# Causal linear attention over 32-row column blocks, with parity copies of the queries, later loads of two weight chunks, and small steps kept in PSUM

### What does this kernel compute?

```python
def phi(x): return softplus(x) + 1e-6
x = x + cross_attention(layernorm(x), ctx)          # 16 heads of 64, 257 keys
# causal linear attention, 16 heads of 16, over 32 positions
xn = layernorm(x)
q, k, v = phi(xn @ Wq.T), phi(xn @ Wk.T), xn @ Wv.T
num[t] = sum(s <= t) (q[t] . k[s]) v[s];  den[t] = sum(s <= t) q[t] . k[s] + 1e-6
x = x + (num / den) @ Wo.T
# 8 routed experts (top 2 of a softmax) of 352 and a shared one of 704, all computed
xn = layernorm(x)
x = x + sum_e combine[e] * ((silu(xn @ wg[e]) * (xn @ wu[e])) @ wd[e]) + shared(xn)
```

### Which lines change?

The features are processed by halves of 128 (queries and keys of one half together) instead of all queries and then all keys. Softplus becomes max(z, log(1 + exp(min(z, 40))) + 1e-6). A matmul now takes one block of 32 features, which holds two heads, on 32 rows of TensorE; so each half needs only two masked copies of the queries, one for even and one for odd heads (`qp`, by `parity`), in place of eight. Score matmuls are 16 a half with 64 columns, in place of 4 with 256. TensorE computes the numerators of both halves back to back, and its `keep_warm` counts there are lower in two places and gone in one. GpSimd no longer makes query copies. ScalarE does two pieces of chunk 3 (`high(3, 0)`, `high(3, 1)`) before and after the guess of the layernorm's root, two pieces of chunk 5 between the first SiLUs, and the pieces after that about one place earlier. The loads of chunks 6 and 7 wait for the numerators instead of the cross attention. Intermediate values of the router and of the three inverse roots are in PSUM instead of SBUF.

```diff
-HIGH_AFTER = {1: ((5, 1), (5, 2)), 2: ((6, 0), (6, 1)), 3: ((6, 2), (7, 0)), 4: ((7, 1), (7, 2)),
-              5: ((8, 0), (8, 1)), 6: ((8, 2), (9, 0)), 7: ((9, 1), (9, 2))}
-WARM = {"start": 9, "norm": 8, "features": 7, "mask": 1, "halves": 1, "divide": 3, "copy": 2, "center": 4}
-QX_BY = {"vector": ((0, 4), (4, 8)), "scalar": ((7, 8), (2, 4)), "pool": ((4, 7), (0, 2))}
-QX_COUNT = {"vector": (1, 2), "scalar": (1, 3), "pool": (1, 2)}
+HIGH_AFTER = {1: ((6, 0),), 2: ((6, 1), (6, 2)), 3: ((7, 0), (7, 1)), 4: ((7, 2), (8, 0)),
+              5: ((8, 1), (8, 2)), 6: ((9, 0), (9, 1)), 7: ((9, 2),)}
+WARM = {"start": 9, "norm": 8, "features": 3, "mask": 1, "divide": 2, "copy": 2, "center": 4}
+SOFT_CAP = 40.0
...
-        O_BANK, LIN_BANK, V_BANK = 1, (6, 3), 7
-        SC_BANK, PV_BANK, Y_BANK = (0, 2), (1, 4), 3
+        O_BANK, LIN_BANK, V_BANK = 1, (6, 7), 5
+        SC_BANK, PV_BANK, Y_BANK = 0, (4, 5), 6
         ROWS_BANK = ((0, 3), (2, 5), (4, 5))
-        OT_BANK, LOG_BANK, DOWN_BANK = (5, 0), 7, 6
+        OT_BANK, LOG_BANK, DOWN_BANK = (7, 0), 7, 6
...
+        root_steps = [ps[:, bank, 480:482] for bank in (1, O_BANK, Y_BANK)]
+        rl = ps[:, LOG_BANK, 2 * E:6 * E].rearrange("p (i e) -> p i e", e=E)
+        rsm = ps[:, LOG_BANK, 8 * E:9 * E]
...
                 elif c == 6:
-                    sp.wait_ge(o_made, 1)
+                    sp.wait_ge(pv_made, KC)
...
-            for c in range(3):
-                low(c)
-            pool.wait_ge(feat_ready, 1)
-            for et, (lo, hi) in enumerate(QX_BY["pool"]):
-                nc.gpsimd.tensor_tensor(qx[et][:, lo:hi], feat[:, 0, et, None, :].broadcast_to([P, hi - lo, P]),
-                                        of_head[:, lo:hi, None].broadcast_to([P, hi - lo, P]), ALU.mult
-                                        ).then_inc(qx_ready["pool"], 1)
-            for c in range(3, CHUNKS):
+            for c in range(CHUNKS):
...
+            high(3, 0)
             guess(1)
+            high(3, 1)
             copy_rowsT(1)
...
-            def feature_abs(j):
-                act.wait_ge(lin_made, j + 1)
-                if j:
-                    act.wait_ge(relu_done, 1)
-                nc.scalar.activation(fa[:, 0, j * D:(j + 1) * D], ps[:, LIN_BANK[j], 0:D], ACT.Abs).then_inc(fa_abs, 1)
-            def feature_exp(j):
-                w = slice(j * D, (j + 1) * D)
-                act.wait_ge(fa_abs, j + 1)
-                nc.scalar.activation(fa[:, 1, w], fa[:, 0, w], ACT.Exp, scale=-1.0).then_inc(fa_exp, 1)
-            def feature_log(j):
-                w = slice(j * D, (j + 1) * D)
-                act.wait_ge(fa_exp, j + 1)
-                nc.scalar.activation(fa[:, 2, w], fa[:, 1, w], ACT.Ln, bias=1.0).then_inc(ln_f, 1)
-            feature_abs(0)
-            feature_exp(0)
-            feature_log(0)
-            feature_abs(1)
-            feature_exp(1)
-            feature_log(1)
-            act.wait_ge(feat_ready, 1)
-            for et, heads in enumerate(QX_BY["scalar"]):
-                for h in range(*heads):
-                    nc.scalar.activation(qx[et][:, h, :], feat[:, 0, et, :], ACT.Identity, scale=of_head[:, h:h + 1]
-                                         ).then_inc(qx_ready["scalar"], 1)
+            for et in range(KC):
+                rest = ps[:, LIN_BANK[et], 2 * P:4 * P]
+                act.wait_ge(capped, et + 1)
+                nc.scalar.activation(rest, rest, ACT.Exp).then_inc(soft_exp, 1)
+                act.wait_ge(soft_exp, et + 1)
+                nc.scalar.activation(soft[:, et, :], rest, ACT.Ln, bias=1.0).then_inc(soft_log, 1)
             act.wait_ge(v_made, 1)
             act.wait_ge(masks, PADS)
             copy(vaug[:, :, 0:LD], ps[:, V_BANK, 0:D].rearrange("p (h e) -> p h e", e=LD)).then_inc(v_ready, 1)
-            for i in range(PIECES):
-                high(3, i)
+            act.wait_ge(q_soft, 2)
+            act.wait_ge(parity_ready, 1)
+            for j in range(2):
+                nc.scalar.activation(qp[:, 1, j, :], ps[:, LIN_BANK[1], 2 * P:3 * P], ACT.Identity,
+                                     scale=parity[:, j:j + 1]).then_inc(qp_ready["scalar"], 1)
+            high(3, 2)
...
+            high(5, 1)
             silu(1)
+            high(5, 2)
...
-                st.link(V.tensor_scalar(lnt[:, n, 2:3], lnt[:, n, 1:2], guess, guess, ALU.mult, ALU.mult))
-                V.scalar_tensor_tensor(lnt[:, n, 3:4], lnt[:, n, 2:3], 1.5, guess, ALU.add, ALU.mult
+                st.link(V.tensor_scalar(root_steps[n][:, 1:2], root_steps[n][:, 0:1], guess, guess, ALU.mult, ALU.mult))
+                V.scalar_tensor_tensor(lnt[:, n, 1:2], root_steps[n][:, 1:2], 1.5, guess, ALU.add, ALU.mult
                                        ).then_inc(ln_root, 1)
                 dve.wait_ge(ln_root, n + 1)
             def half_variance(n):
-                st.add(V.tensor_scalar(lnt[:, n, 1:2], mv[:, n, 1:2], LN_EPS, -0.5, ALU.add, ALU.mult))
+                st.add(V.tensor_scalar(root_steps[n][:, 0:1], mv[:, n, 1:2], LN_EPS, -0.5, ALU.add, ALU.mult))
...
-            def head_queries(et):
-                lo, hi = QX_BY["vector"][et]
-                V.tensor_tensor(qx[et][:, lo:hi], feat[:, 0, et, None, :].broadcast_to([P, hi - lo, P]),
-                                of_head[:, lo:hi, None].broadcast_to([P, hi - lo, P]), ALU.mult
-                                ).then_inc(qx_ready["vector"], 1)
-            dve.wait_ge(lin_made, 2)
-            V.tensor_scalar(fm[:, 1], bank3(LIN_BANK[1], 4)[:, 0:KC], 0.0, None, ALU.max).then_inc(relu_done, 1)
-            dve.wait_ge(fa_abs, 1)
-            V.tensor_scalar(fm[:, 0], bank3(LIN_BANK[0], 4)[:, 0:KC], 0.0, None, ALU.max).then_inc(relu_done, 1)
-            dve.wait_ge(relu_done, 2)
-            for j in range(2):
-                dve.wait_ge(ln_f, j + 1)
-                V.scalar_tensor_tensor(feat[:, j].rearrange("p k t -> p (k t)"),
-                                       fm[:, j].rearrange("p k t -> p (k t)"), EPS, fa[:, 2, j * D:(j + 1) * D],
-                                       ALU.add, ALU.add).then_inc(feat_ready, 1)
-                if j == 0:
-                    dve.wait_ge(feat_ready, 1)
-                    head_queries(0)
-            head_queries(1)
-            dve.wait_ge(masks, ALL_MASKS)
-            for et in range(KC):
+            def cap(et):
+                dve.wait_ge(lin_made, et + 1)
+                V.tensor_scalar(ps[:, LIN_BANK[et], 2 * P:4 * P], ps[:, LIN_BANK[et], 0:2 * P], SOFT_CAP, None, ALU.min
+                                ).then_inc(capped, 1)
+            def features(et):
+                dve.wait_ge(soft_log, et + 1)
+                z = ps[:, LIN_BANK[et], 0:2 * P]
+                V.scalar_tensor_tensor(kf[:, et, :], soft[:, et, P:2 * P], EPS, z[:, P:2 * P],
+                                       ALU.add, ALU.max).then_inc(kf_ready, 1)
+                V.scalar_tensor_tensor(ps[:, LIN_BANK[et], 2 * P:3 * P], soft[:, et, 0:P], EPS, z[:, 0:P],
+                                       ALU.add, ALU.max).then_inc(q_soft, 1)
+            def masked(et):
+                dve.wait_ge(masks, ALL_MASKS)
                 dve.wait_ge(sc_made, et + 1)
-                V.tensor_tensor(am[:, et], ps[:, SC_BANK[et], 0:D].rearrange("p (h t) -> p h t", t=T),
-                                causal[:, None, :].broadcast_to([P, LH // KC, T]), ALU.mult).then_inc(am_ready, 1)
+                V.tensor_tensor(am[:, et].rearrange("p (r j) t -> p r j t", j=2),
+                                ps[:, SC_BANK:SC_BANK + 4, 2 * T * et:2 * T * et + 2 * T
+                                   ].rearrange("p r (j t) -> p r j t", t=T),
+                                causal[:, None, None, :].broadcast_to([P, 4, 2, T]), ALU.mult).then_inc(am_ready, 1)
+            cap(0)
+            cap(1)
+            features(0)
+            dve.wait_ge(parity_ready, 1)
+            dve.wait_ge(q_soft, 1)
+            V.tensor_tensor(qp[:, 0], ps[:, LIN_BANK[0], None, 2 * P:3 * P].broadcast_to([P, 2, P]),
+                            parity[:, :, None].broadcast_to([P, 2, P]), ALU.mult).then_inc(qp_ready["vector"], 1)
+            features(1)
+            masked(0)
+            masked(1)
...
-                st.add(V.tensor_scalar(rsm[:, 2:3], rsm[:, 1:2], 1e-20, None, ALU.mult))
+                st.add(V.tensor_scalar(tiny[:], rsum_e[:], 1e-20, None, ALU.mult))
                 st.wait()
                 st.add(V.tensor_copy(top8[:, 1, 0:2], top8[:, 0, 0:2]))
-                st.add(V.scalar_tensor_tensor(rsm[:, 3:4], top8[:, 0, 0:1], top8[:, 0, 1:2], rsm[:, 2:3],
+                st.add(V.tensor_scalar(rsm[:, 3:4], top8[:, 0, 0:1], top8[:, 0, 1:2], tiny[:],
                                               ALU.add, ALU.add))
                 st.wait()
-                st.add(V.match_replace(rl[:, 2, :], top8[:, 1, :], rl[:, 1, :], 0.0))
+                st.add(V.match_replace(others[:], top8[:, 1, :], rl[:, 1, :], 0.0))
```

(104 more changed lines are left out.)

### Where does the old version spend its time?

One profiled execution on the slowest core, in us unless ns is written; L12 is line 12 of the kernel. 1 busy time (PEld: TensorE's weight loads), 2 busy tenths in 40 slices (PEclk: granted clock), 3 DMA queues, 4 the chain that ended last, 5 costly groups with the idle time before them and its releaser, 6 DMA issues.

```text
span 112.3 us, 2433 instructions; the slowest of 8 cores (109.8 to 112.3 us)
## 1 busy us (share of the span) xinstructions
PE 103.0 (92%) x940; PEld 92.3 (82%) x940; DVE 58.0 (52%) x161; ACT 61.1 (54%) x139; POOL 77.4 (69%) x75
## 2 busy tenths in 40 slices
PE   4939999979999999999997978989999999999990
PEld 4919998758889898887995956969989999999990
DVE  0430048799868959640317395368972344313431
ACT  4100029353739677997602599464559668664520
POOL 5300019899999495789994079999507999999900
PEclk9999999999999999999999999999999999999999
DMA  3799997999899617400799999700003910000001
GB/s 54 55 254 401 190 293 178 315 367 349 275 332 352 258 49 253 173 0 0 259 292 278 299 286 381 311 7 6 0 0 105 347 61 0 6 0 0 0 0 47
DMA packets 5564, 19.18 MB, mean 171 GB/s; under 512 B 1073, under 2 KB 2866, under 8 KB 4018
## 3 DMA queue, kind: packets, MB, share of 16 engines
q1 hardware_dynamic: 5410, 19.03, 54.0%
q10 hardware_dynamic: 144, 0.00, 0.1%
HBM read 18.90 MB, written 0.13 MB: 170 GB/s over the span
## 4 chain that ended last, share of the span: by engine, by line
PE 71%; DVE 16%; DMA 6%; issue 2%; ACT 2%; SPq 0%
PE ps L954 7%; DMA wq<-in_wqT 6%; PE ps L956 6%; PE ps L955 6%; PE ps L979 6%; PE ps L1024 4%; PE ps L1234 4%; PE ps L1229 4%; PE ps L1228 4%; PE ps L1070 4%; PE ps L993 3%; PE ps L1139 3%; PE ps L1084 3%; PE ps L1244 3%; PE ps L1027 2%; PE ps L1152 2%
## 5 line engine op out<-in xcount | busy, mean ns | idle before, releaser
L493 POOL TENSOR_TENSOR fw_l<-fw_raw,fw_h 128x768 fp32r<-128x768 f32 (+2 forms) x30 | 50.2, 1717 | 7.5 <-ACT fw_h L521 7.5
L521 ACT ACTIVATE fw_h<-fw_raw 128x768 fp32r<-128x768 f32 (+2 forms) x30 | 21.9, 791 | 0.0
L928 DVE TENSOR_TENSOR hT_l<-ps,hT_h 128x384 fp32r<-128x384 f32 (+1 forms) x10 | 5.3, 530 | 16.2 <-ACT hT_h L521 16.1
L1228 PE MATMUL ps<-fw_h,x_h 128*128 128x384 f32 (+1 forms) x38 | 13.3, 351 | 0.2 <-ACT x_h L521 0.2
L962 PE MATMUL ps<-ident 128*128 128x128 f32 x70 | 11.4, 318 | 1.6 <-POOL ident L435 1.6
L1229 PE MATMUL ps<-fw_l,x_h 128*128 128x384 f32 (+1 forms) x38 | 12.6, 333 | 0.0
L962 PEld LDWEIGHTS ps<-ident 128*128 128x128 f32 x70 | 10.6, 228 | 2.2 <-POOL ident L435 1.6
L559 ACT ACTIVATE ps<-ps,mx 128x257 f32<-128x257 f32 x16 | 7.1, 447 | 5.8 <-DVE mx L768 3.7
L657 ACT ACTIVATE sg<-ps,lnt 128x384 f32<-128x384 f32 (+1 forms) x10 | 5.4, 555 | 7.9 <-PE ps L1234 6.1
L1234 PE MATMUL ps<-fw_h,x_l 128*128 128x384 f32 (+1 forms) x38 | 9.7, 336 | 0.0
L453 POOL COPY bkd<-bk_sb 64x8 f32<-64x8 f32 x2 | 0.4, 194 | 12.2 <-DMA bk_sb<-in_bk 12.2
(11 more groups left out here) (149 smaller groups left out, 246.8 us busy)
## 6 DMA issues: line engine op xcount, KB each, us to landing
fw_raw<-in_ffn SPq DMA_DIRECT2D x9, 1152.0 KB, 12.5
ct<-in_ctxT SPq DMA_DIRECT2D x4, 258.0 KB, 12.1
wq<-in_wqT SPq DMA_DIRECT2D x2, 512.0 KB, 7.6
wk<-in_wk SPq DMA_DIRECT2D x2, 512.0 KB, 10.0
cn<-in_ctx SPq DMA_DIRECT2D x4, 256.0 KB, 10.3
wv<-in_wvT SPq DMA_DIRECT2D x1, 1024.0 KB, 15.0
wo<-in_woT SPq DMA_DIRECT2D x1, 1024.0 KB, 15.2
lw<-in_lwT SPq DMA_DIRECT2D x1, 1024.0 KB, 17.2
```

Source lines behind the costliest of these rows:

```text
L493: nc.gpsimd.tensor_tensor(fw_l[s][:, w], fw_raw[s][:, w], f32(fw_h[s][:, w]), ALU.subtract).then_inc(fw_low, 1)
L521: return nc.scalar.activation(dst, src, ACT.Identity)
L1228: mm(dst, x3_h[:, kc, :], weights(fw_h, kc), start=kc == 0, stop=False)
```

### What were the times without the change?

| | before |
|---|---|
| median of 3 runs | 114.14 us (113.42 to 114.23) |
| profiled execution, its own time | 114.13 us |
| its span, slowest core (core 2) | 112.3 us |
| spans of the other cores | 109.8 to 110.7 us |
| TensorE busy | 103.0 us, 92% |
| VectorE busy | 58.0 us, 52% |
| ScalarE busy | 61.1 us, 54% |
| GpSimd busy | 77.4 us, 69% |
| DMA, mean over the span | 171 GB/s, 19.18 MB |

### What did the forecast say?

The prediction took the chain between TensorE, ScalarE and VectorE, not one engine, as the bound where the change acts. It summed -2.5 + 0.95 - 0.2 = -1.75 us, from 114.14 to 112.4 us, between 110.9 and 113.7.

### What happened to the run time?

The edit cost 1.7% of the run time.

The changed kernel took 117.91 us (median of 5 runs, 115.38 to 123.69), against 113.91 us for the kernel before (113.42 to 114.23). The ratio to the kernel before is 1.0173, 95% interval 1.0093 to 1.0253. It rests on the two fastest runs, 115.38 and 116.31 us, since the 123.69 us run had two cores at a granted clock of 0.82 to 0.83 and the other two (117.91 and 117.94 us, clocks of 0.955 to 1.000) lie over 1.5% above the fastest.

What follows compares the result with a forecast made beforehand.

Steps and rivals of the forecast that it cites:

- the last quotient at 69.2. That is 2.5 us less.: Linear attention: the new chain's last quotient ends at 69.2 us, where it ended at 71.70, 2.5 us less.
- the durations of the old steps: Linear attention chain: about 0.3 us per 128-column step, 0.42 for 256 columns, 0.66 for a half's numerators.
- The wait of ScalarE's guess: Second layernorm root: guess waits behind a piece of chunk 3, landing at 59.2 us, and slips 0.95 us to about 60.05.
- the router's step: VectorE's router step: 1.88 us shrinks to about 0.2, in PSUM and with GpSimd freed earlier; counted as 0.2 us gained.
- The later loads of chunks 6 and 7: Weight loads issued later by the change: they have some 7 us in hand; no term in the sum.
- The named way to the other side: Chunk 3 lands 2.5 us or more later on some core, holding up guess and all behind by 3.5 us: 115.2 us.

### Why was the prediction wrong?

It forecast 112.4 us, 1.75 less than before, and the kernel came out 1.7% (0.9 to 2.5%) slower.

The main cause is a term that the sum lacked. Behind the numerators TensorE ran out of instructions. Its program comes by DMA in blocks of 16 KB; the change puts 32 score matmuls in the place of 8 and runs the second scores and both halves' numerators back to back, 320 recorded instructions in 1.8 us, and a block edge happened to lie two instructions behind the last numerator. TensorE stopped there on all eight cores, with gaps of 1.8 to 3.4 us from one matmul's start to the next, and on six of them the granted clock fell to half, the 1.2 GHz level. From the last quotient to the third layernorm it took 3.22 to 6.59 us instead of 1.73. With the warming matmuls ahead of that place made fewer and wider, 56 instructions less and the same columns of work, the gap was gone and the kernel took 112.56 us, ratio 0.9854 (0.9764 to 0.9944) to the kernel before where the changed one has 1.0173: about 3.2% of the time is this stop. With 72 instructions more at its start, the old kernel got the same stop, on every core. The Trainium skill, "Runtime: NRT & Kernel Launch", section "Instruction fetch mechanics", says that an engine's instructions are refilled in blocks of 16 KiB (256 instructions) over a DMA queue of its sequencer's own, and that crossing an edge is mostly hidden; by the block size this case agrees (16 KB a packet), and for a burst of short matmuls it shows an edge that isn't hidden.

The failed step is the one that moved the end of the numerators and let everything behind it follow unchanged: "the last quotient at 69.2. That is 2.5 us less." Up to the quotient it held, about 2.76 us less on every core (12.60 to 9.84 us from the guess on), so the durations of the old steps were good terms. Behind the quotient the forecast put nothing for TensorE, and it cost 1.5 to 4.9 us: what was not asked is whether TensorE's next instructions were there.

The wait of ScalarE's guess (its first estimate of the second layernorm's root) for the landing of the weight chunk 3 was right in mechanism. It was put at 0.95 us and measured at 0.75 to 1.78 us on four of the eight cores (1.78 on the slowest) and nothing on the others. With the guess moved ahead of the chunk's first piece it was gone on all cores, and the kernel took 116.28 us, ratio 1.0083 (1.001 to 1.0157); with the wider warming matmuls as well it took 110.29 us, ratio 0.967 (0.9548 to 0.9793).

For the router's step, the forecast was 1.88 us down to about 0.2 us and a gain of 0.2 us. It took 0.28 us, and from the third layernorm to the end it took 38.4 to 38.5 us on six cores and 38.9 on two, where before it took 38.8 on all. Of the two reasons given, PSUM and an idle GpSimd, the second is enough. In the kernel before, the step ended within 0.02 us of a GpSimd piece on all eight cores; with 72 instructions more at its start, when the stop had let GpSimd finish, the same code took 0.20 or 0.21 us without PSUM. What the move to PSUM brings isn't shown.

The later loads of chunks 6 and 7 were said to have 7 us in hand and otherwise not to matter. They did matter, the other way round: with them at their old place the gap grew to 4.4 to 5.7 us and the kernel took 118.9 us in its two fastest runs. The block of instructions then began to move 3.5 to 4.8 us behind the first numerator, after 1.2 to 1.8 MB of other data, where it began after 0.9 to 2.2 us with nothing else moving.

The named way to the other side, a chunk 3 that lands 2.5 us late, didn't happen: the guess lost at most 1.78 us. The slower result came from elsewhere. With the stop alone removed, 112.56 us was measured against 112.4 forecast. That it is so close is in part luck: over the cores of that kernel the second layernorm began at 54.2 to 58.3 us, a spread larger than any term of the sum.

### What carries over to other kernels?

Where many short instructions run back to back on one engine, count them: here 256 that started within 1.5 to 2.6 us outran the delivery of the program, and 256 in 6.3 us did not. Where it stops depends on everything ahead of it, so that any edit of the instruction count, even in filler, can bring or remove microseconds. An "issue" gap at the same instruction on every core, with one packet on the instruction queue just before it ends, is its mark. Filler made of fewer, wider matmuls moved the edge here without lengthening the work around it (9.84 us from the guess to the last quotient with either), and big loads should not be in flight at that moment. And before a piece of work is put ahead of a step on the path because the engine is idle there, look at when its data land on each core, not on one.

### What did the runs show of the hardware?

- The end of an instruction packet and the next matmul were 1.3 to 1.6 us apart on all eight cores of the changed kernel, and the packet itself took 0.9 to 1.3 us. With no other data moving, the packet began 0.9 to 1.1 us behind the first numerator on seven cores (2.2 us on core 2). With loads of 1152 KB in flight, the two of chunks 6 and 7 at their old place, it began after 3.5 to 4.8 us. In the old kernel with 72 instructions more, it began after 0.95 us where 0.20 MB of other data had moved in between, and after 3.57 us where 1.40 MB had.
- The clock makes such a stop dearer than it is, and not on every core: in the changed kernel the granted clock went to 0.50 on six of the eight cores during or behind the stop (core 2: from 69.2 to 76.0 us) and stayed at 1.00 on two, which went from the last quotient to the third layernorm in 3.22 and 3.44 us; the six took 4.14 to 6.59. Cores 1 and 7 stood about equally long, 1.59 and 1.67 us, and took 5.14 and 3.44 us, the first at the lower clock.
- The 16 score matmuls of a half, 64 columns on a block of 32 rows each (32 records), took 0.41 us, where 4 of 256 columns (8 records) took 0.64 us: the block form is quicker, at 4 times the instructions.
- VectorE's small router step took 1.88 us and ended with GpSimd's piece on all eight cores of the kernel before; the same code took 0.20 or 0.21 us when GpSimd's last piece was over, or ended during it.
